# The write of zeros between two indirect transfers covers one column instead of 128

### What is the reference?

```python
edge_index = jnp.stack([src, dst])
h = jnp.maximum(_layernorm(x, axis=-1), 0.0)
x = x + _L0_gnn_ref(h, edge_weight, edge_index, 2)      # two hops: sum of edge_weight * x[src] per dst
h = jnp.maximum(_layernorm(x, axis=-1), 0.0)
x = x + _L1_gnn_ref(h, edge_index, L1_gnn_W, L1_gnn_b)  # normalised by degree, h @ W
h = jnp.maximum(_layernorm(x, axis=-1), 0.0)
x = x + _L2_gnn_ref(h, edge_index, ...)                 # x + sum of x[src], then two matrix products
h = jnp.maximum(_layernorm(x, axis=-1), 0.0)
x = x + _L3_gnn_ref(h, src, dst, edge_attr_32, ...)     # message from x[row], x[col] and 32 edge features
return x
```

### What was edited?

The tile `spacer` has one column instead of 128, so that both writes of it cover 128x1 elements. Their number (1,232 and 392), their places and their semaphore stay.

```diff
-        spacer = sb("spacer", [P, P])
+        spacer = sb("spacer", [P, 1])
```

### What did one profiled run look like?

The page is one execution under the profiler, slowest core; times in us unless marked ns, Lnnn a source line. Parts: engine busy times, 40 slices in busy tenths (PEclk is TensorE's granted clock), DMA queues, the critical chain, the costliest instruction groups (busy, mean ns, idle before and its releaser), DMA issues.

```text
span 4704.5 us, 62199 instructions
## 1 busy us (share of the span) xinstructions
PE 3569.8 (76%) x18706; PEld 2857.0 (61%) x18706; DVE 3029.7 (64%) x7232; ACT 2010.4 (43%) x5132; POOL 3707.5 (79%) x4405
## 2 busy tenths in 40 slices
PE   5666666666659999976777777888738888787884
PEld 3443444444459998975565566666636766676763
DVE  5544343443546656547999977999857767676761
ACT  3344343443401111115655646566514545454552
POOL 6788888888878888878778745888857888888875
PEclk8676676766755555558999989999968999898997
DMA  8433333332344444433344333554433323323220
GB/s 284 117 45 58 45 58 48 55 59 37 42 78 88 82 84 87 86 42 105 108 132 131 111 103 116 170 166 151 170 121 113 122 72 93 101 75 119 76 72 21
DMA packets 335500, 452.20 MB, mean 96 GB/s; under 512 B 208111, under 2 KB 233301, under 8 KB 334740
## 3 DMA queue, kind: packets, MB, share of 16 engines
q1 hardware_dynamic: 159268, 361.69, 22.2%
q0 software_dynamic: 176000, 87.72, 15.7%
HBM read 258.41 MB, written 225.53 MB: 103 GB/s over the span
## 4 chain that ended last, share of the span: by engine, by line
POOL 26%; DVE 20%; PE 11%; issue 9%; ACT 3%; DMA 3%; DVEq 0%; SPq 0%; POOLq 0%; ACTq 0%
POOL ga L926 10%; POOL out_x L1057 9%; DVE acc L1944 3%; PE tp L1255 3%; DVE st L2183 3%; POOL xu L1000 3%; PE tp L1242 3%; POOL spacer L935 2%; POOL spacer L1056 2%; DVE wide L2200 2%; DMA xu<-acc,osl 2%; PE mm L1100 1%; PE mm L1131 1%; DVE xf L1944 1%; DVE wide L2210 1%
## 5 line engine op out<-in xcount | busy, mean ns | idle before, releaser
L926 POOL DMA_INDIRECT ga<-table,ptr_i x784 | 818.7, 1044 | 131.2 <-issue 122.2
L1000 POOL DMA_INDIRECT xu<-acc,osl x392 | 622.7, 1588 | 146.9 <-issue 105.2
L1205 PE MATMUL tp<-xw,cc 128*128 128x394 f32 x784 | 412.4, 625 | 338.7 <-DVE cc L2011 247.6
L1205 PEld LDWEIGHTS tp<-xw,cc 128*128 128x128 f32 x784 | 141.6, 220 | 596.9 <-ACT found L1527 321.3
L1057 POOL DMA_INDIRECT out_x<-acc,out_idx x392 | 442.0, 1128 | 67.0 <-issue 62.5
L1242 PE MATMUL tp<-us,wide 128*128 128x64 f32 x1568 | 416.9, 422 | 87.0 <-DVE us L2139 49.0
L926 POOL DMA_INDIRECT ga<-xu,map_idx x392 | 410.9, 1048 | 67.1 <-issue 62.7
L1242 PEld LDWEIGHTS tp<-us,wide 128*128 128x128 f32 x1568 | 380.0, 332 | 91.8 <-DVE us L2139 49.2
L1255 PE MATMUL tp<-acc,wide 128*128 128x64 f32 x1560 | 423.3, 427 | 0.8
L1558 ACT ACTIVATE acc<-tp,h 128x64 f32<-128x64 f32 x392 | 102.0, 311 | 691.3 <-PE tp L1255 614.6
L935 POOL MEMSET spacer<- 128x128 f32 x1232 | 272.9, 222 | 154.7 <-DVE us L2227 79.1
(11 more groups left out here) (376 smaller groups left out, 9536.4 us busy)
## 6 DMA issues: line engine op xcount, KB each, us to landing
wide<-xu SPq DMA_DIRECT2D x84, 448.0 KB, 4.3
zx<-key_rows SPq DMA_DIRECT2D x28, 896.0 KB, 4.6
out_x<-wide SPq DMA_DIRECT2D x56, 448.0 KB, 3.9
table<-acc SPq DMA_DIRECT2D x56, 448.0 KB, 2.6
xf<-xs SPq DMA_DIRECT2D x56, 448.0 KB
wide<-table SPq DMA_DIRECT2D x56, 448.0 KB, 6.5
xu<-in_x SPq DMA_DIRECT2D x25, 1000.0 KB, 5.8
hop_even<-zeros SPq DMA_DIRECT2D x1, 12544.0 KB, 38.6
```

The costliest lines, as they stand in the source:

```text
L926: nc.gpsimd.indirect_dma_start(o[:, g, :], None, table, bass.IndirectOffsetOnAxis(idx[:, g:g + 1], 0)).then_inc(s, 16)
L1000: nc.gpsimd.indirect_dma_start(xu, bass.IndirectOffsetOnAxis(osl[b][:, g:g + 1], 0), acc[b][:, g, :], None, compute_op=ALU.add).then_inc(f ...
L1205: f.key_row.raise_by(nc.tensor.matmul(tp[1][:, at:at + KEYS], reach[:, g * P:g * P + P], key_steps, start=True, stop=True), ("g", b, g))
```

### How long did it take before?

| what | value |
|---|---|
| median of three runs | 4707.16 us (4703.31 to 4715.33) |
| the profiled execution | 4706.33 us, span 4704.5 us |
| GpSimd (POOL) busy | 3707.5 us, 79% of the span |
| TensorE (PE) busy | 3569.8 us, 76% |
| VectorE (DVE) busy | 3029.7 us, 64% |
| ScalarE (ACT) busy | 2010.4 us, 43% |
| chain that ended last | POOL 26%, DVE 20%, PE 11%, issue 9% |
| of it, writes of `spacer` | 2% at line 935, 2% at line 1056 |
| granted TensorE clock, mean | 0.774 of full speed |

### Faster or slower?

Faster: a run takes 1.6% less time than it did.

The changed kernel takes 4632.98 us (median of four runs, 4630.69 to 4636.57), the kernel before 4705.24 us in the runs beside it. The ratio is 0.984, with a 95% interval of 0.983 to 0.986: 72 us less.

The account below looks back on a forecast made before the run. The prediction took GpSimd to bound the last pass. Its 56 to 72 us saved there, with 10 us from the middle passes that might be taken back, made 4707 - 65 = 4642 us, range 4590 to 4715 us.

Parts of the forecast that it names:

- The last pass is bound by GpSimd: Last pass, 3620 to 4530 us: GpSimd busy for 800.03 of 910 us and never resting, TensorE and VectorE with room.
- 0.09 to 0.12 us for each write, with a floor of 0.30 us: Between transfers: the short write saves up to 0.12 us, or 0.09 us if the gap cannot go below 0.30 us.
- the number of pairs: Last pass: the saving counts on 618 pairs of write and transfer, 56 to 72 us in all.
- the case without a floor: Last pass: the gap between transfers falls from 0.39 to 0.28 us, the upper end of 56 to 72 us.
- The middle passes may add 10 us: Middle passes, 2120 to 3450 us: perhaps 10 us saved, most of the shorter writes turning into longer waits for VectorE.
- As much may be taken back: Shrinking steps of 81 us show waits on TensorE and VectorE, and transfers stall more often, perhaps undoing the middle passes' 10 us.
- The way to the other side: Last pass: one in four of 618 transfers takes 1.6 us, adding 98 us, about 4740 us; chance of slower 0.15.

### Why was the prediction right?

The measured time is 4633 us against a forecast of 4642 us in a range of 4590 to 4715 us. The main cause: the write sits in GpSimd's own chain, between one indirect transfer and the next, and in the last pass, where it starts 392 gathers and 392 scatters, GpSimd is the bound: between 3640 and 4430 us it waits for no other engine, and near the two ends for 66 us in all, as long after the change (67 us). With one column the write fits into a gap of 0.30 us that is there anyway; with 128 columns the gap was 0.39 us, which made the last pass 70 us longer.

**"The last pass is bound by GpSimd": right**, but for those 66 us. With the short write in the last pass alone, the middle passes left as they were, the kernel took 4639.5 us against 4712.4 us, which is all of the gain. A last pass 6% shorter drew TensorE along: in the same 824 us (3616 to 4440 us) it worked 724.88 us instead of 688.65 us.

**"0.09 to 0.12 us for each write, with a floor of 0.30 us": right, at the floor.** With no write at all the gap was 0.30 us and the kernel took 4627.2 us, 6 us from the changed one, which may be noise. Gathers gained 0.09 us and scatters 0.08 us from start to start. The write of one column still shows as 117 ns, but those nanoseconds are hidden: two of them, started 0.03 us apart, left the gap at 0.30 us and the kernel at 4634.3 us. Made to run in turn, the two opened the gap to 0.42 us and the kernel took 4730.3 us. By the Trainium skill ("GPSIMD Engine Reference", section 3.1), a simple loop bound by its port runs at 1.03 cycles an element; at the 1.2 GHz of its example that is an estimate of 0.86 ns for each column. The rows agree within 4%: (222 - 117) / 127 = 0.83 ns, and a write of 256 columns took 106 ns more than one of 128.

**The term that was sized too low: the number of pairs.** The prediction multiplied by the 618 pairs between 3620 and 4530 us. The last pass has 784: its gathers start at 3483 us, long before its first scatter at 3624 us, and its scatters run to the end. 392 x 0.09 + 392 x 0.08 = 67 us, against 70 us measured between the start of the last pass and the end. That the forecast of 65 us came so near is in part luck: at the floor, which is what held, its 618 pairs give 56 us, and the middle of its 56 to 72 us is higher only by the case without a floor, which no run bears out.

**"The middle passes may add 10 us": too much, in the right direction at most.** Their writes became 82 us shorter, and all that lies before the last pass 4 us. With the writes of the middle passes left long, the last pass began just as early (3478.8 against 3479.4 us, one profiled execution each), so even the 4 us are not shown to be theirs. GpSimd waited longer for VectorE instead, 95.2 and 64.9 us after 79.1 and 49.7 us, and its gathers there took longer: those of the second layer 1081 ns in the mean after 1048 ns (13 us in all), those of the third 431.0 us in all after 421.6 us. With the writes there left long the second layer's stayed at 1045 ns.

**"As much may be taken back" by waits and stalls: it was not, in the last pass.** The mean of a scatter fell from 1128 to 1108 ns, that of the last pass's gathers from 1013 to 1008 ns, and the waits for VectorE near its ends stayed at 66 to 67 us. Transfers grew in the middle passes alone, where it cost nothing that can be seen.

**The way to the other side did not come, and was read from the wrong rows.** The prediction feared that a smaller gap would turn more transfers of 0.98 us into ones of 1.6 us. In the last pass 87 transfers took over 1.5 us before and 70 after (over 1.3 us: 96 and 94). The long ones have another neighbour. GpSimd and VectorE, before and then after:

```profile
3958.60 2.08 DVE L2435 TENSOR_TENSOR xw<-xw,wide 128x896 f32<-128x896 f32 x2
3958.93 1.61 POOL L1057 DMA_INDIRECT out_x<-acc,out_idx  x1 [0.16 <-issue]
3960.52 0.24 POOL L1056 MEMSET spacer<- 128x128 f32 x1
3960.60 2.08 DVE L2439 TENSOR_TENSOR xw<-xw,dis_d 128x896 f32<-128x896 f32 x2
3960.92 1.62 POOL L1057 DMA_INDIRECT out_x<-acc,out_idx  x1 [0.16 <-issue]
```

```profile
3930.28 2.08 DVE L2435 TENSOR_TENSOR xw<-xw,wide 128x896 f32<-128x896 f32 x2
3930.52 1.69 POOL L1057 DMA_INDIRECT out_x<-acc,out_idx  x1 [0.19 <-issue]
3932.18 0.15 POOL L1056 MEMSET spacer<- 128x1 f32 x1
3932.28 2.08 DVE L2439 TENSOR_TENSOR xw<-xw,dis_d 128x896 f32<-128x896 f32 x2
3932.52 1.70 POOL L1057 DMA_INDIRECT out_x<-acc,out_idx  x1 [0.19 <-issue]
```

The same operations of VectorE, two of 1.04 us each, stand beside the same transfers in both, and one transfer passes every 2.0 us, whatever the write takes: 1.61 us of transfer and 0.38 of gap before, 1.69 and 0.31 after. The shorter write gives nothing there. The same traces hold a comparison. These operations (lines 2435, 2439 and 2443) read both inputs from SBUF. Operations of the same size that read one input from PSUM (`mm`; lines 2457, 2482 and 2499) leave a transfer short, as here before:

```profile
3974.55 0.98 POOL L1057 DMA_INDIRECT out_x<-acc,out_idx  x1 [0.16 <-POOL spacer L1056]
3974.65 1.08 DVE L2457 TENSOR_TENSOR wide<-wide,mm 128x896 f32<-128x896 f32 x1
```

Sorted by the VectorE operation that covers most of a transfer's first microsecond, 36 of the 37 transfers of the last pass beside the first three lines took over 1.5 us before the change, and 36 of 37 after it; beside the other three lines none of 54 before and of 60 after took over 1.00 us. That VectorE holds the transfers up by reading SBUF twice is what the rows suggest; no run took these operations away, and beside line 2475, which also reads two tiles of SBUF, only half of the transfers were long. The Trainium skill ("SBUF — State Buffer", section "SBUF: two separate sides") states that a VectorE operation with two SBUF inputs keeps GpSimd from a port that they share only where the GpSimd operation reads SBUF. The rows are in line with it if a transfer that takes its row numbers from a tile in SBUF, as these do, counts as such a read, which no run here shows.

The shares of the chain of waits (POOL 26%, DVE 20% before; POOL 19%, DVE 1% after) were no use for this. By engine they add up to 72% and 26% of the span in the two profiles, and the chain begins at 1330 us in the first and at 3388 us in the second, so the shares aren't comparable.

### What carries over to other kernels?

Between back-to-back transfers that GpSimd issues, look at the gap from the end of one to the start of the next rather than at busy time: here a write of up to about 0.13 us (the 0.30 us that is there without it less the 0.17 us that follow a longer write, an estimate) cost nothing that could be measured. What exceeds that cost its whole length for each pair of undelayed transfers where GpSimd waits for nobody, nearly nothing where VectorE sets the pace of the transfers, and nothing that could be seen where GpSimd waits for another engine anyway. Count the pairs over the whole bound stage, ends included, and multiply by the change of the period from start to start. Before adding the durations of two instructions, check that they do not lie over each other.

### What did the runs show of the hardware?

- From the end of an indirect transfer to the start of the next GpSimd takes 0.30 us with nothing between them, and as long with one or two independent one-column writes.
- A second independent write started 0.02 to 0.03 us after the first, though each shows 0.11 to 0.15 us; with a wait between them it mostly started 0.17 to 0.20 us after the first.
- A write of 128 columns took 195 ns on one partition and 222 to 241 ns on 128 partitions, so the partitions are not quite free: 27 to 46 ns.
- The gap after a longer write is the write and 0.16 to 0.17 us; after a write of one column the profile shows 0.19 us, the rest of the floor.
- Nearly all indirect transfers took 1.6 to 1.7 us beside VectorE operations on 128x896 that read two tiles of SBUF (lines 2435, 2439, 2443; 36 of 37 took over 1.5 us), and 0.94 to 1.0 us beside ones of the same size that read one input from PSUM.
